# Sending a small row of softmax maxima ahead of two large weight transfers, and splitting the last maxima ahead of a routing table

### Which function is being tuned?

```
h = relu(window(x) @ W.T + b)                    # then scaled and shifted
n = layernorm(h)
q, k, v = split(n @ attn_W + attn_b)             # 16 heads of 16
scores = k q^T / 4, masked
prob = softmax(scores)
h = h + (prob v) @ out_W + out_b
n2 = layernorm(h)
top 4 of 16 experts per row, weights normalised
h = h + sum of weight * expert(n2) + shared expert(n2)
expert(z) = (silu(z @ w1.T) * (z @ w3.T)) @ w2.T
```

### What was edited?

In SyncE's program the transfers of the second half of the maxima are issued at the top of the step for s < 7, that is in the step s = 6 before the waits for, and the issue of, the w13 loads; in the step s = 7 they stay behind the first slots' loads. In the other steps the order is the same as before. In VectorE's program the split of the second half of the maxima goes ahead of the first part of the slots' table in the step s = 7.

```diff
             def step(s, p, F, M, X, R):
                 f, m = s + 2, s + 1
+                if X and s < B - 1:
+                    send_maxima(s, 1)
                 if s == B - 2:
                     sp.wait_ge(v_mm_ready, NT * B)
                     sp.wait_ge(parts_ready, 4 * B)
...
                     for j in range(DEEP):
                         load_slot(j)
-                if X:
                     send_maxima(s, 1)
                 if X and M:
                     send_maxima(m, 0)
...
                 beside = s == B - 1
                 for h in range(H):
+                    if X and h == 0:
+                        split_maxima(s, 1)
                     if beside and h in (0, 2, 4):
                         slots_table(h // 2, 0)
                     if F and not M and h == 9:
                         clear_values()
-                    if X and h == 0:
-                        split_maxima(s, 1)
```

### Where does the old version spend its time?

The page is one execution under the profiler, slowest core; times in us unless marked ns, Lnnn a source line. Parts: engine busy times, 40 slices in busy tenths (PEclk is TensorE's granted clock), DMA queues, the critical chain, the costliest instruction groups (busy, mean ns, idle before and its releaser), DMA issues.

```text
span 732.5 us, 14242 instructions
## 1 busy us (share of the span) xinstructions
PE 602.1 (82%) x4020; PEld 434.1 (59%) x4020; DVE 512.1 (70%) x1844; ACT 275.2 (38%) x601; POOL 413.4 (56%) x643
## 2 busy tenths in 40 slices
PE   5967998999889889989884779988999999999000
PEld 4634655756556547566552457667788888888000
DVE  3455776776857867868674545587877888888495
ACT  2302364453443534534542245434334344433000
POOL 5321453545947838759564356536676565566375
PEclk9867999999999999999997989999999999999555
DMA  5364407527265283381594323325596555552695
GB/s 162 83 133 91 106 19 163 160 72 171 62 144 125 64 176 96 100 183 45 125 273 163 93 91 91 117 74 170 173 287 177 163 155 148 162 163 71 247 411 195
DMA packets 65500, 104.50 MB, mean 143 GB/s; under 512 B 13544, under 2 KB 52407, under 8 KB 65041
## 3 DMA queue, kind: packets, MB, share of 16 engines
q1 hardware_dynamic: 48673, 73.96, 38.1%
q0 software_dynamic: 11840, 24.98, 10.0%
q10 hardware_dynamic: 4912, 4.65, 2.1%
HBM read 60.21 MB, written 44.95 MB: 144 GB/s over the span
## 4 chain that ended last, share of the span: by engine, by line
PE 47%; DVE 15%; POOL 12%; issue 5%; DMA 4%; ACT 2%; SPq 1%; POOLq 0%; DVEq 0%
PE ex L830 13%; PE pv L844 7%; PE pv L613 4%; PE work L816 4%; POOL total L1608 3%; PE mx L830 3%; PE work L649 3%; POOL expert_rows L1510 2%; DMA Qs<-nmT 2%; PE work L629 2%; DVE nmax L1157 2%; PE mx L838 2%; POOL rstd L1543 1%; PE ex L599 1%; DVE nmax L1160 1%
## 5 line engine op out<-in xcount | busy, mean ns | idle before, releaser
L1594 POOL DMA_INDIRECT results<-scaled,place_i x108 | 105.4, 976 | 66.5 <-issue 51.5
L899 ACT ACTIVATE P<-ex 128x742 f32<-128x742 f32 x128 | 100.7, 786 | 52.2 <-PE ex L601 51.8
L1510 POOL DMA_INDIRECT expert_rows<-n,row_i x96 | 101.9, 1061 | 20.5 <-issue 20.2
L830 PE MATMUL ex<-w,rowsT 128*128 (+1 forms) x432 | 111.7, 381 | 1.7 <-ACT rowsT L1021 1.1
L1521 POOL TENSOR_SCALAR_AFFINE_SELECT P<-P 128x256 f32<-128x256 f32 x128 | 52.4, 410 | 74.6 <-ACT P L899 73.7
L1157 DVE TENSOR_REDUCE nmax<-mx 128x1 f32<-128x371 f32 x128 | 68.8, 537 | 29.2 <-PE mx L584 28.9
L844 PE MATMUL pv<-w,hiddenT 128*128 (+1 forms) x264 | 79.1, 382 | 0.2 <-DVE scaled L1403 0.2
L830 PEld LDWEIGHTS ex<-w,rowsT 128*128 128x128 f32 x432 | 73.7, 190 | 8.3 <-issue 2.6
L1021 ACT ACTIVATE rowsT<-work 128x256 f32<-128x256 f32 x132 | 50.6, 383 | 62.0 <-PE work L816 60.9
L1364 DVE COPY hiddenT<-mx 128x128 f32<-128x128 f32 x132 | 38.4, 291 | 46.1 <-PE mx L838 45.8
L1543 POOL TENSOR_TENSOR rstd<-mv,neg_half 128x1 f32<-128x1 f32 (+1 forms) x48 | 27.9, 581 | 60.2 <-DVE mv L1231 58.5
(11 more groups left out here) (207 smaller groups left out, 1310.7 us busy)
## 6 DMA issues: line engine op xcount, KB each, us to landing
rows<-expert_rows SPq DMA_DIRECT2D x108, 134.5 KB
yc<-results SPq DMA_DIRECT2D x24, 512.0 KB, 10.9
qk_scratch<-qkp SPq DMA_DIRECT2D x16, 576.0 KB, 3.6
Qs<-qk_scratch SPq DMA_DIRECT2D x96, 96.0 KB, 3.1
w<-w_in SPq DMA_DIRECT2D x3, 2176.0 KB, 12.1
Ks<-qk_scratch SPq DMA_DIRECT2D x16, 288.0 KB, 4.8
Ks<-qk_scratch SPq DMA_DIRECT2D x16, 192.0 KB, 5.3
expert_rows<-n SPq DMA_DIRECT2D x24, 128.0 KB
```

Source lines behind the costliest of these rows:

```text
L830: mm = pe.matmul(hid_place(j), rowsT[:, j % 2, 128 * c:128 * (c + 1)], w13[:, c, bass.ds(expert[n], 1), :].rearrange("p a h -> p (a h)") i ...
L899: nc.scalar.activation(P[:, h % 8, :, :], ex[:, :, 0:T], ACT.Exp).then_inc(exp_done, 1)
L1510: nc.gpsimd.indirect_dma_start(out=expert_rows, out_offset=bass.IndirectOffsetOnAxis(ap=row_i[0:ROWS[t], n:n + 1], axis=0), in_=n2[0:ROWS[ ...
L1594: nc.gpsimd.indirect_dma_start(out=results, out_offset=bass.IndirectOffsetOnAxis(ap=place_i[:, u:u + 1], axis=0), in_=scaled[:, u, :], in_ ...
```

### How fast was the old version?

| what | value |
|---|---|
| median of 3 runs | 735.5 us (731.41 to 735.76) |
| the profiled execution | 734.25 us, span 732.5 us |
| TensorE busy | 602.1 us, 82% |
| VectorE busy | 512.1 us, 70% |
| GpSimd busy | 413.4 us, 56% |
| chain that ended last | PE 47%, DVE 15%, POOL 12%, DMA 4%; of this "DMA Qs<-nmT 2%" |
| L599, first score product of a head | 128 times, mean 331 ns |
| w13, two transfers of 2,176 KB | median 15.0 us from issue to landing |
| Qs<-nmT, rows of maxima | 5.8 KB a transfer |
| all transfers into Qs | median 3.1 us from issue to landing |
| granted TensorE clock, slice 384.6 to 402.9 us | 7 tenths; in the slices around it 9 |

### What was predicted before the run?

The prediction took TensorE's wait for the row, then TensorE's own work, to bound the kernel: 735.5 - 9.2 - 1.2 + 0.6 - 0.7 = 725.0 us, range 722.0 to 728.5.

### What happened to the run time?

Change in run time: -1.4%.

The kernel takes 724.79 us in the median (722.14 to 725.48), against 735.15 us before (731.41 to 735.76); the ratio is 0.9857, with a 95% interval of 0.9818 to 0.9895. The forecast was 725.0 us. The profiled execution has a span of 723.2 us, against 732.5.

The account below looks back on a forecast made before the run.

Parts of the forecast that it names:

- The wait, 9.2 us: Before the ninth head's scores in step s = 6: TensorE's idle time for the row of maxima goes, giving 9.2 us.
- The cause, weights ahead in the queue: In the queue at s = 6: the row lands behind two expert-weight transfers of 2,176 KB each, which took about 15 us.
- The row lands "near 379": In step s = 6: issued first, the row takes 3 us and lands near 379, well ahead of 384.4.
- 1.2 us back from the products that ran slowed behind the wait: Scores and products with V right behind the wait, at s = 6: without the idle time about 1.2 us returns.
- 0.6 us taken back by VectorE and GpSimd: In these heads of s = 6: VectorE's work until 386.35 and GpSimd at its limit take back an estimated 0.6 us.
- The split ahead of the table, 0.7 us: Last maxima: splitting before the table's five operations gains 0.7 us of 3.55 us idle; the transpose's bank still waits.
- The rest shifts as a whole: Behind the last maxima's split: the chain is TensorE's work and should shift as a whole; no separate term.
- The rival, that the head stacks issued just before hold the row and the wait stays: At s = 6: only 0.7 us won, ending at 734.8 us; no own chance, but within 1% had 0.14.

### Why was the prediction right?

The main cause of the gain is the order in SyncE's queue: the small row of maxima no longer stands behind 4.35 MB of expert weights. TensorE's wait for it before the ninth head of the step s = 6, 9.18 us, is gone; the ninth head's scores start 14.33 us into the step instead of 23.01, 8.7 us of the 10.8 us by which the profile from there on is shorter (361.96 to 351.20). With the row's move alone the kernel took 728.05 us against 734.59, ratio 0.9902; with the earlier split of the last maxima alone 733.02, ratio 0.9981; with both 724.79 against 735.15, ratio 0.9857.

The steps of the forecast's sum (735.5 us less 9.2, less 1.2, plus 0.6, less 0.7), one by one:

- **The wait, 9.2 us: right, 8.7 us measured.** A wait of 0.48 us for ScalarE's exponentials, hidden behind the larger one, shows itself instead.
- **The cause, weights ahead in the queue: right.** With half of the weights ahead of the row the wait was 3.75 us; with the weights issued from ScalarE's queue at about the same time, 0.99 us. So the wait came from the row's place in the queue. From its issue to its use, or to its landing where that came earlier, the row took 18.2 us behind all of the weights, 13.4 behind half of them, 11.05 beside them in another queue, and 6.8 with the weights behind it. The traffic beside the row thus still costs some 4 us, most of it hidden behind the heads that TensorE has to do in the meantime.
- **The row lands "near 379", 3 us after its issue: too early, without harm.** It was issued at 376.18 and landed at 383.0, since the transfers issued before it, the stacks of Q and K of the last batch and the rows stored for the experts, were still ahead of it; the trace's semaphore updates have the last piece of those at 381.7. TensorE could use it from 385.85, so 2.8 us were to spare, and not the 5.4 that the forecast had.
- **1.2 us back from the products that ran slowed behind the wait: right in its place, and lost again behind it.** From the ninth to the tenth head's scores TensorE took 3.80 us before and 2.45 after, 1.35 less. But the products at 395.37 then took 2.66 us where 1.44 is full pace, and the output projection 4.51 us where it had taken 2.83; the products before the projection, 2.39 us before, gave 0.95 back. The stretch as a whole, from the ninth head to the last step, took 25.80 us before and 26.48 after, 25.65 with the row's move alone. Why the projection is slowed is open: it took 4.31 to 4.51 us in all five changed kernels, the one with the earlier split alone among them.
- **0.6 us taken back by VectorE and GpSimd: not told apart.** It lies in the same stretch as the slowed products. The two terms together were put at a gain of 0.6 us and measured a loss of 0.7.
- **The split ahead of the table, 0.7 us: mis-sized, twice that.** The idle time before the last transposes of maxima fell from 3.55 to 2.15 us. The move alone gave 1.4 us of time (ratio 0.9981, 0.9967 to 0.9995), and by the medians 3.3 us on top of the row's move (728.05 to 724.79). Some 0.4 us of the idle time is not the split's: the layer norm ahead of it began 1.80 us into the step before and 1.43 after. The split now starts right behind that layer norm, and its first operation took 0.25 us instead of 0.61; the wait for the table's first operation, which reads the shared bank, cost only 0.14 us of work.
- **The rest shifts as a whole: nearly.** From those transposes to the end of the span both kernels with the split first took 306.4 to 306.5 us, the four without it 307.7 to 308.4. So about another 1.3 us goes with the split's place, by one profile of each kernel. Why was not tried. Between before and after, 0.3 us of it had come by the last head's scores, 0.9 by TensorE's last products (they start 252.4 and 251.4 us behind the transposes), the rest behind them. Slowed heads don't explain it: two of the last step's first scores took 0.49 to 0.52 us before, and two after.

So 725.0 against 724.79 is partly luck: half a microsecond too much for the wait and 1.3 too much for the stretch behind it are balanced by some 2 us that came with the split's move beyond its term. Nor does the profile as a whole agree so closely: its step s = 6 begins 1.5 us later than before (372.00 against 370.54), ahead of the change, and over six kernels that are alike up to there this start ranged from 369.18 to 373.57.

The rival, that the head stacks issued just before hold the row and the wait stays, is refuted by the changed kernel itself: the same stacks were ahead of the row and no wait for it was left. It was right in part: 6.8 of the 18.2 us were left with no weights ahead of the row. The weights paid nothing for going second: they landed by 395.3, and the expert work first reads them at about 419.

### What carries over to other kernels?

A wait whose releaser is a transfer of a few kilobytes is read from the queue: look at what was issued just before it, and send the small urgent transfer first when the large one has time. Where the order can't be turned, another queue does about as much (726.2 us with the weights on ScalarE's, against 728.05 with the order turned, without the split's move in either). In these profiles the slowed stretch right behind the wait does go with the wait: the scores behind it took 0.49 us in the three kernels that waited 3.75 us or more, and 0.32 or 0.33 in the three that waited 0.99 or less. But it is no net gain until the stretch behind it is measured as a whole, which here took 25.65 us with the row's move alone against 25.80 before.

### What was not expected of the hardware?

The granted clock fell in busy stretches too: after the change the 24 products at 395.37 took 2.66 us instead of 1.44 with no idle time named just before them. The place of such slowed stretches differed from profile to profile, except that the output projection took 4.31 to 4.51 us in all five changed kernels, and 2.83 in the one before. The 26 us behind the ninth head ranged over 2.5 us (25.65 to 28.15) with them, about what the second move is worth (1.4 us alone, 3.3 on top of the row's move).
